# Epsilon inside ScalarE's logarithm, expert 0's weights ahead of a second copy of x, and the experts' sum turned earlier

## The chip, the cores and the metric

One core of one Trainium2 chip. The metric is the device time of one execution in microseconds, the median of several runs. Engines are written TensorE (PE in the profile), VectorE (DVE), ScalarE (ACT), GpSimd (POOL) and SyncE (SP). All instruction times are from one profiled execution of the kernel before.

## The reference

```python
x = x + xattn(layernorm(x), ctx, ctx, ...)      # x: 16 x 64 x 128, eps 1e-5
x = x + ffn(layernorm(x), ...)

def xattn(q, k, v, ...):                         # an mLSTM cell, 8 heads of 16
    ig, fg = [q,k,v] @ ig_k + ig_b, [q,k,v] @ fg_k + fg_b
    log_D = where(tril, cs[s] - cs[t] + ig[t], -inf)   # cs: running sum of log_sigmoid(fg)
    m = max(log_D);  C = (q k^T / sqrt(16)) * exp(log_D - m)
    h = (C / (max(|sum C|, exp(-m)) + 1e-6)) v
    return (h - mean) * rsqrt(var + 1e-6) * weight     # per head

def ffn(x, ...):
    n = layer_norm(x, g1, be1); x = x + n + (n @ mix_w + mix_b)
    n = layer_norm(x, g2, be2)                   # eps 1e-5
    comb = top-2 of softmax(n @ router_w), 8 experts
    return x + sum_e comb[e] * (silu(n @ w1[e] + b1[e]) @ w2[e] + b2[e])   # F = 512
```

Inverse square roots come in seven groups: the first norm, the heads' norm of two halves, the two norms after the attention (one group of 8 columns for each half, since a norm of a norm is written with a second scale and epsilon), and the norm of the mixed rows in two halves.

## The kernel before

The 1024 tokens are eight tiles of 128, handled as two halves of four. All dense products are in fp32r with a high and a low part of both factors: three matmuls of 128x512 for each 128x512 of output.

Every engine has an instruction list of its own, written by hand, with semaphores between them. The order in which an engine's steps stand in the code is the order in which they run.

- SyncE issues the loads in this order: x by time, the gates' kernels and biases, x2 (the second copy of x, called x in the profile, for the residual), expert 0's weights into `raw` slot 0 (`load_raw`, two DMAs), the vectors, the small weights, expert 1's weights. `load_next(2, 0)` waits until expert 0's weights have been split. ScalarE's queue issues the context. SyncE issues the four stores, two for each half, when `fin` of the half is there.
- VectorE, at the start: statistics of x (L584, L587), first inverse root, `qn` (L617), split of expert 0's weights into high and low part (L628, L624), input gates (L646), forget gates (L648, L654), running maxima, then `weigh` (L702) in turn with TensorE's `values` (L1151) and ScalarE's `decay` (L439).
- An inverse root: VectorE writes var*scale + eps to `rs_in`; ScalarE takes a logarithm of it (L375) and Exp with scale -0.5 (L377) as a guess; VectorE multiplies `rs_in` by -0.5 (L591) and does one Newton step (L597, L602, L603). VectorE's order is `heads_norm` (L755, L757, L758), `norms_stats` (L782, L786, L794, L795), `norms_out` (L805, L810), `mixed_stats` (L818), `mixed_out` (L827, L831). ScalarE then applies the norm (`centre`, L457), TensorE transposes (L1229), ScalarE copies with scale and shift (`affine_t`, L463), GpSimd makes the first norm's rows (`first_norm`, L340). TensorE adds these (L1244), the mixing product (L1248) and its bias (L1237), with filler matmuls of no use for the result (L1047) at fixed places, 19 of them behind the last `values`.
- The expert loop: 32 chunks of 128 hidden rows, four to an expert. `turn(g)` is the up product of chunk g + 2 (L1263, L1264, L1267) and the down product of chunk g (L1338 to L1340). ScalarE does Silu twice for each chunk (L520, L524), VectorE the low part (`h_low`, L898). When an expert is done, VectorE weighs its output (`weigh_y`, L954) and adds it to `acc` (`add_y`, L961).
- The end: `acc` (experts 0 to 6) is turned to tokens by `to_tokens`, four transposes for each half (L1404); half 0 ahead of chunk 31's down product, half 1 behind it. VectorE adds it to `base` (`base_add`, L1018). The last chunk is split in halves (L1010). Then the last expert's output is weighed (L1034), turned by TensorE and added (`result`, L1026), and stored (L292).

## Time and profile before

| | |
|---|---|
| three timed runs | 152.41, 153.44, 153.70 us; median 153.44 |
| the profiled execution | 152.56 us, its span 150.7 us |
| mean granted TensorE clock | 0.995 |
| busy share of the span | TensorE 93%, VectorE 80%, ScalarE 68%, GpSimd 7% |
| bytes moved by DMA | 10.86 MB |

The span is counted from the first to the last instruction of the profiled execution; its own time has 1.9 us more. A step of TensorE at full clock is about 0.23 us for one matmul of 128x512. A line of the timeline gives the start, the duration, the engine, the source line, the operation with its output and inputs, the count where equal ones are merged, and in brackets the idle time before it and what ended it. In the chain the first column is the start, the second how long the chain was in that piece.

### The profile page before, as it was taken

The page shows a single profiled execution, that of the slowest core. Times are in us where ns is not written, and L with a number is a line of the kernel's source. Part 1 is how long each engine was busy: PE and PEld are TensorE (multiplying, and loading weights), DVE is VectorE, ACT ScalarE, POOL GpSimd, SP SyncE. Part 2 cuts the span into 40 slices and gives each one's busy share as a digit, 9 for nine tenths or more (in the row PEclk, how much of TensorE's full clock was granted, in tenths as well). Part 3 has the DMA queues.
Part 4 walks back from the last instruction along what each step waited for, and adds up shares of the span by engine and source line. Part 5 has one row for each costly group of instructions (what it writes and reads, how often), then busy time and mean ns, then how long its engine had stood idle before and what let it go on. Part 6 is the DMA issues. An engine that isn't in the chain of part 4 may idle for free.

```text
span 150.7 us, 2769 instructions
## 1 busy us (share of the span) xinstructions
PE 140.2 (93%) x983; PEld 107.3 (71%) x983; DVE 120.4 (80%) x273; ACT 102.6 (68%) x146; POOL 10.0 (7%) x32
## 2 busy tenths in 40 slices
PE   7998889879998999999999999999999999999960
PEld 2477658557486688778878888888878888888840
DVE  6787896898887879979668878878968968969690
ACT  4869677633546799985688688687687787788400
POOL 6300000012344000000000000000000000000000
PEclk9999999999999999999999999999999999999997
DMA  3996500320000000003997400500500000000005
GB/s 84 257 240 170 141 4 0 82 64 4 0 0 2 0 0 4 0 0 80 461 431 289 139 5 0 139 0 0 139 0 0 0 0 0 0 0 7 0 0 139
DMA packets 11541, 10.86 MB, mean 72 GB/s; under 512 B 1749, under 2 KB 10242, under 8 KB 11274
## 3 DMA queue, kind: packets, MB, share of 16 engines
q1 hardware_dynamic: 10474, 10.19, 23.0%
q10 hardware_dynamic: 1056, 0.52, 1.3%
q8 instruction: 7, 0.11, 0.3%
q14 instruction: 4, 0.03, 0.1%
HBM read 10.15 MB, written 0.56 MB: 71 GB/s over the span
## 4 chain that ended last, share of the span: by engine, by line
PE 72%; DVE 13%; DMA 4%; ACT 3%; issue 2%; SPq 2%; POOL 1%; DVEq 0%; POOLq 0%
PE ps L1338 10%; PE ps L1263 10%; PE ps L1340 10%; PE ps L1264 10%; PE ps L1339 10%; PE ps L1267 10%; DMA gbias<-in_L_xattn_igate_bias 4%; PE ps L1151 3%; PE ps L1229 1%; DVE cmat L702 1%; PE ps L1404 1%; DVE st L782 1%; PE ps L1047 1%; PE ps L1256 1%; DVE h_f L768 1%
## 5 line engine op out<-in xcount | busy, mean ns | idle before, releaser
L520 ACT ACTIVATE h_f<-ps,b_now 128x1024 f32<-128x1024 f32 x30 | 33.7, 1124 | 18.1 <-PE ps L1267 18.1
L898 DVE TENSOR_TENSOR h_lo<-h_f,h_hi 128x1024 fp32r<-128x1024 f32 x30 | 36.7, 1223 | 7.5 <-ACT h_hi L524 7.4
L524 ACT ACTIVATE h_hi<-ps,b_now 128x1024 fp32r<-128x1024 f32 x30 | 33.5, 1115 | 0.0
L1338 PE MATMUL ps<-h_hi,w_hi 128*128 128x512 f32 x64 | 25.6, 401 | 0.0
L1263 PE MATMUL ps<-n_hi,w_hi 128*128 128x512 f32 x64 | 25.4, 396 | 0.0
L1340 PE MATMUL ps<-h_lo,w_hi 128*128 128x512 f32 x64 | 25.3, 396 | 0.0
L1264 PE MATMUL ps<-n_hi,w_lo 128*128 128x512 f32 x64 | 25.3, 395 | 0.0
L1339 PE MATMUL ps<-h_hi,w_lo 128*128 128x512 f32 x64 | 25.2, 393 | 0.0
L1267 PE MATMUL ps<-n_lo,w_hi 128*128 128x512 f32 x64 | 24.9, 389 | 0.0
L1340 PEld LDWEIGHTS ps<-h_lo,w_hi 128*128 128x128 f32 x64 | 12.0, 188 | 3.0
L1338 PEld LDWEIGHTS ps<-h_hi,w_hi 128*128 128x128 f32 x64 | 12.0, 188 | 2.9 <-DVE h_lo L898 0.2
L1267 PEld LDWEIGHTS ps<-n_lo,w_hi 128*128 128x128 f32 x64 | 12.0, 188 | 2.8
L1263 PEld LDWEIGHTS ps<-n_hi,w_hi 128*128 128x128 f32 x64 | 12.0, 188 | 2.8
L1264 PEld LDWEIGHTS ps<-n_hi,w_lo 128*128 128x128 f32 x64 | 12.0, 188 | 2.7
L1339 PEld LDWEIGHTS ps<-h_hi,w_lo 128*128 128x128 f32 x64 | 12.0, 188 | 2.6
L1151 PEld LDWEIGHTS ps<-v,cmat 128*64 128x64 f32 x128 | 7.8, 138 | 4.3 <-DVE cmat L702 2.5
L1151 PE MATMUL ps<-v,cmat 128*64 128x34 f32 x128 | 8.5, 225 | 2.3 <-DVE cmat L702 2.2
L624 DVE TENSOR_TENSOR w_lo<-raw,w_hi 128x1024 fp32r<-128x1024 f32 x8 | 9.7, 1218 | 0.0
L954 DVE SCALAR_TENSOR_TENSOR part_all<-ps,vecs_t,comb_all 128x1024 f32<-128x1024 f32 x6 | 7.7, 1279 | 0.8 <-PE ps L1340 0.8
L1047 PE MATMUL ps<-ident_bf 128*128 128x512 bf16 x31 | 7.9, 379 | 0.0
L1054 PE MATMUL ps<-warm_bf 128*128 128x512 bf16 x19 | 6.7, 526 | 1.1 <-DVE warm_bf L558 1.1
L375 ACT ACTIVATE rs_ln<-rs_in 128x8 f32<-128x8 f32 (+2 forms) x7 | 1.5, 212 | 8.8 <-DVE rs_in L795 4.1
(188 smaller groups left out, 189.5 us busy)
## 6 DMA issues: line engine op xcount, KB each, us to landing
raw<-in_L_ffn_w SPq DMA_DIRECT2D x16, 256.0 KB, 3.3
comb_all<-comb_dram SPq DMA_DIRECT2D x1, 3072.0 KB, 11.5
comb_all<-comb_dram SPq DMA_DIRECT2D x1, 1024.0 KB, 4.5
comb_all<-in_ctx ACTq DMA_DIRECT2D x2, 256.0 KB, 5.4
comb_all<-in_x SPq DMA_DIRECT2D x2, 256.0 KB, 4.7
x<-in_x SPq DMA_DIRECT2D x2, 256.0 KB, 5.7
out<-y SPq DMA_DIRECT2D x4, 128.0 KB, 2.5
onw<-n_L_xattn_outnorm_weight SPq DMA_DIRECT2D x1, 64.0 KB, 3.7
```

Source lines behind the costliest of these rows:

```text
L520: act.activation(h_f[:, g % 2, :], src, ACT.Silu, bias=bias)
L524: act.activation(h_hi[:, g % 4, :], src, ACT.Silu, bias=bias).then_inc(s["a_hi"], 1)
L624: dve.tensor_tensor(w_lo[:, slot, :], raw[:, slot, :], w_hi[:, slot, :].bitcast(F32), ALU.subtract).then_inc(s["wlo"], 1)
L898: dve.tensor_tensor(h_lo[:, g % 4, :], h_f[:, g % 2, :], h_hi[:, g % 4, :].bitcast(F32), ALU.subtract).then_inc(s["v_lo"], 1)
L1047: pe.matmul(ps[:, bank, :], ident_bf[:], ident_bf[:, None, :].to_broadcast([128, 4, 128]), start=True, stop=True)
L1151: m = pe.matmul(o, cmat[:, n % 2, h], v2[:, j, h], start=True, stop=True)
L1263: pe.matmul(o, hi, n2_hi[:, cols], start=True, stop=False)
L1264: pe.matmul(o, lo, n2_hi[:, cols], start=False, stop=False)
L1267: return pe.matmul(o, hi, n2_lo[:, cols], start=False, stop=True)
L1338: pe.matmul(o, hi, h_hi[:, g % 4, cols], start=(c == 0), stop=False)
L1339: pe.matmul(o, lo, h_hi[:, g % 4, cols], start=False, stop=False)
L1340: return pe.matmul(o, hi, h_lo[:, g % 4, cols], start=False, stop=(c == FC - 1))
```

## The change

- `rs_in` goes. ScalarE's logarithm reads the variance itself, with the scale as a number and epsilon as its bias from a new tile `eps` (128 x 3, three memsets of VectorE at the start). The norms of the attention's output need two logarithms for each half, with different scales and epsilons, then one Exp over both. VectorE computes -0.5*scale*var - 0.5*eps in one step (`minus_half`). The semaphore that ScalarE waits on is the variance's own; the second heads' step that it waited for falls away.
- SyncE issues expert 0's weights ahead of x2.
- The stores of rows 64 to 127 go out on ScalarE's queue, those of rows 0 to 63 on SyncE's.
- `to_tokens` of both halves of `acc` stands ahead of turn 6 (down product of chunk 30). VectorE does `base_add(0)` between the two halves of the last split and `base_add(1)` behind them, ahead of the last expert's weighing.

Call sites that only lose or gain an argument are left out of the diff below, and the semaphores' names.

```diff
@@ -42,7 +42,9 @@
 AHEAD, LAST = 3, NX * FC - 1
-RS_WRITTEN = [0, 1, 2, 4, 5, 7, 8, 9]
+EPS_LN, EPS_HEADS, EPS_TWICE = 0, 1, 2
+LN_DONE = [0, 1, 2, 4, 5, 7, 8, 9]
@@ -133,7 +135,7 @@
         cmat = sb("cmat", [128, 2, NH, S])
-        rs_in = sb("rs_in", [128, 7, 32])
+        eps = sb("eps", [128, 3])
         rs_ln = sb("rs_ln", [128, 7, 32])
         rs_0 = sb("rs_0", [128, 7, 32])
         rs_h = sb("rs_h", [128, 7, 32])
...
@@ -250,9 +252,9 @@
             for n, bias in ((0, fg_b), (1, ig_b)):
                 sp.dma_start(gbias[:, 8 * n:8 * n + 8],
                              bias.rearrange("(a h) -> a h", a=1).to_broadcast([128, NH])).then_inc(s["ld_gate"], 16)
+            load_raw(sp, 0, 0)
             for jp in range(2):
                 sp.dma_start(x2[64 * jp:64 * jp + 64], x2v[jp]).then_inc(s["ld_x2"], 16)
-            load_raw(sp, 0, 0)
             sp.dma_start(vecs[B1_AT:G1_AT, :], b1.rearrange("e (c f) -> (e c) f", f=128)).then_inc(s["ld_vecs"], 16)
             for n, v in enumerate((g1, be1, g2, be2)):
                 sp.dma_start(vecs[G1_AT + n:G1_AT + n + 1, :],
@@ -288,8 +290,7 @@
             for half in range(2):
                 h4 = slice(4 * half, 4 * half + 4)
                 sp.wait_ge(s["v_fin"], half + 1)
-                for jp in range(2):
-                    sp.dma_start(outv[jp, :, h4], fin[64 * jp:64 * jp + 64, h4]).then_inc(s["out_done"], 16)
+                sp.dma_start(outv[0, :, h4], fin[0:64, h4]).then_inc(s["out_done"], 16)
             sp.wait_ge(s["out_done"], 64)
...
@@ -369,14 +370,35 @@
                 act.activation(top_side[0:64, q], h8[0:64, :, None].to_broadcast([64, NH, S]), ACT.Copy
                                ).then_inc(s["c_sides"], 1)
-            def rsqrt_guess(u, k, n):
-                act.wait_ge(s["v_rs"], RS_WRITTEN[k])
-                act.activation(rs_ln[:, u, 0:n], rs_in[:, u, 0:n], ACT.Ln).then_inc(s["a_rs"], 1)
-                act.wait_ge(s["a_rs"], 2 * k - 1)
-                act.activation(rs_0[:, u, 0:n], rs_ln[:, u, 0:n], ACT.Exp, scale=-0.5).then_inc(s["a_rs"], 1)
-            rsqrt_guess(0, 1, NT)
+            def rsqrt_guess(k, u, *parts):
+                for at, src, scale, eps_at in parts:
+                    n = src.shape[-1]
+                    act.activation(rs_ln[:, u, at:at + n], src, ACT.Ln, bias=eps[:, eps_at:eps_at + 1], scale=scale
+                                   ).then_inc(s["a_rsln"], 1)
+                act.wait_ge(s["a_rsln"], LN_DONE[k])
+                act.activation(rs_0[:, u, 0:at + n], rs_ln[:, u, 0:at + n], ACT.Exp, scale=-0.5
+                               ).then_inc(s["a_rs"], 1)
+            def guess_heads(half, k):
+                act.wait_ge(s["v_hv"], half + 1)
+                rsqrt_guess(k, 1 + half, (0, hv[:, half], 1.0 / DH, EPS_HEADS))
+            def guess_norms(half, k):
+                act.wait_ge(s["v_mv1"], 8 * half + 8)
+                var = mv1[:, 4 * half:4 * half + 4, 1]
+                rsqrt_guess(k, 3 + half, (0, var, 1.0, EPS_LN), (4, var, 1.0 + 1e-5, EPS_TWICE))
+            def guess_mixed(half, k):
+                act.wait_ge(s["v_mv2"], 8 * half + 8)
+                rsqrt_guess(k, 5 + half, (0, mv2[:, 4 * half:4 * half + 4, 1], 1.0, EPS_LN))
+            act.wait_ge(s["v_small"], 8)
+            act.wait_ge(s["v_stats"], 2 * NT)
+            rsqrt_guess(1, 0, (0, mv[:, :, 1], 1.0, EPS_LN))
             for a in range(2):
                 act.wait_ge(s["t_ctx"], 4 * (a + 1))
                 act.activation(c_t[:, 4 * a:4 * a + 4].rearrange("p j b t -> p (j b t)"), ps[:, 2 + a, :],
@@ -465,7 +487,7 @@
             for n in range(NT):
                 if n == 6:
-                    rsqrt_guess(1, 2, 32)
+                    guess_heads(0, 2)
                 decay(n)
                 if n == 1:
                     place_v(1, 7)
@@ -482,20 +504,20 @@
                     q_diag(1, n - 2)
                 if n == 4:
                     squares(0)
-            rsqrt_guess(3, 3, 8)
+            guess_norms(0, 3)
...
@@ -551,6 +573,10 @@
                 act.wait_ge(s["t_up"], LAST + 1 + half)
                 act.activation(h_f[:, 1, cols], src, ACT.Silu, bias=bias)
                 act.activation(h_hi[:, 3, cols], src, ACT.Silu, bias=bias).then_inc(s["a_hi"], 1)
+            for half in range(2):
+                h4 = slice(4 * half, 4 * half + 4)
+                act.wait_ge(s["v_fin"], half + 1)
+                act.dma_start(outv[1, :, h4], fin[64:128, h4]).then_inc(s["out_done"], 16)
         @blk.vector
         def _(dve):
@@ -563,6 +589,8 @@
                 m = dve.memset(rank[:, e:e + 1], float(NX - e))
             m.then_inc(s["v_small"], 1)
             dve.memset(ones_row[:], 1.0).then_inc(s["v_small"], 1)
+            for at, value in ((EPS_LN, 1e-5), (EPS_HEADS, 1e-6), (EPS_TWICE, 1e-10)):
+                dve.memset(eps[:, at:at + 1], value).then_inc(s["v_small"], 1)
             for t in (ig_blk, nl_blk):
                 dve.memset(t[:], 0.0).then_inc(s["c_blkzero"], 1)
...
@@ -586,13 +614,14 @@
                 dve.wait_ge(s["v_stats"], j + 1)
                 dve.bn_aggr(mv[:, j], stats[:, j]).then_inc(s["v_stats"], 1)
-            def rsqrt_begin(u, n):
-                k.mark(dve.tensor_scalar(rs_h[:, u, 0:n], rs_in[:, u, 0:n], -0.5, None, ALU.mult))
+            def minus_half(u, at, var, scale, eps_now):
+                n = var.shape[-1]
+                k.mark(dve.tensor_scalar(rs_h[:, u, at:at + n], var, -0.5 * scale, -0.5 * eps_now, ALU.mult, ALU.add))
             def rsqrt_end(u, n, guess, dst, times=None):
-                dve.wait_ge(s["a_rs"], 2 * guess)
+                dve.wait_ge(s["a_rs"], guess)
                 r0 = rs_0[:, u, 0:n]
                 k.mark(dve.tensor_tensor(rs_t[:, u, 0:n], r0, r0, ALU.mult))
                 if times is not None:
@@ -605,9 +634,7 @@
             dve.wait_ge(s["v_stats"], 2 * NT)
-            dve.tensor_scalar(rs_in[:, 0, 0:NT], mv[:, :, 1], 1e-5, None, ALU.add).then_inc(s["v_rs"], 1)
-            dve.wait_ge(s["v_rs"], 1)
-            rsqrt_begin(0, NT)
+            minus_half(0, 0, mv[:, :, 1], 1.0, 1e-5)
             rsqrt_end(0, NT, 1, rstd[:])
             dve.wait_ge(s["v_newton"], 1)
             dve.scalar_tensor_tensor(out=mr0[:], in0=mv[:, :, 0], scalar=-1.0, in1=rstd[:], op0=ALU.mult,
@@ -747,18 +774,16 @@
                 k.wait()
                 k.mark(dve.tensor_tensor(rn2[:, half], rn[:, half], rn[:, half], ALU.mult))
-            def heads_norm(half, guess):
+            def heads_norm(half):
                 u = 1 + half
                 k.wait()
                 dve.wait_ge(s["a_usq"], 2 * half + 2)
                 k.then(dve.tensor_reduce(v16[:, half], usq[:, half].rearrange("p (c d) -> p c d", d=DH), axis=AX.X,
                                          op=ALU.add))
-                k.then(dve.tensor_tensor(hv[:, half], v16[:, half], rn2[:, half], ALU.mult))
-                dve.tensor_scalar(rs_in[:, u, :], hv[:, half], 1.0 / DH, 1e-6, ALU.mult, ALU.add
-                                  ).then_inc(s["v_rs"], 1)
-                dve.wait_ge(s["v_rs"], RS_WRITTEN[guess])
-                rsqrt_begin(u, 32)
+                dve.tensor_tensor(hv[:, half], v16[:, half], rn2[:, half], ALU.mult).then_inc(s["v_hv"], 1)
+                dve.wait_ge(s["v_hv"], half + 1)
+                minus_half(u, 0, hv[:, half], 1.0 / DH, 1e-6)
             def heads_scale(half, guess):
                 rsqrt_end(1 + half, 32, guess, hf[:, half], rn[:, half])
@@ -786,16 +811,13 @@
                     dve.bn_aggr(out[:, t], st[:, t]).then_inc(sem_v, 1)
                 dve.wait_ge(sem_v, 8 * half + 8)
-            def norms_stats(half, guess):
+            def norms_stats(half):
                 h4, u = slice(4 * half, 4 * half + 4), 3 + half
                 tile_stats(half, st1, mv1, [x_mid[:, t] for t in range(4 * half, 4 * half + 4)], s["v_mv1"])
-                dve.tensor_scalar(rs_in[:, u, 0:4], mv1[:, h4, 1], 1e-5, None, ALU.add).then_inc(s["v_rs"], 1)
-                dve.tensor_scalar(rs_in[:, u, 4:8], mv1[:, h4, 1], 1.0 + 1e-5, 1e-10, ALU.mult, ALU.add
-                                  ).then_inc(s["v_rs"], 1)
-                dve.wait_ge(s["v_rs"], RS_WRITTEN[guess])
-                rsqrt_begin(u, 8)
+                minus_half(u, 0, mv1[:, h4, 1], 1.0, 1e-5)
+                minus_half(u, 4, mv1[:, h4, 1], 1.0 + 1e-5, 1e-10)
             def norms_out(half, guess):
@@ -810,14 +832,12 @@
                         dve.tensor_scalar(nrow[:, t], x_mid[:, t], mv1[:, t, 0:1], r1[:, half, 1, i:i + 1],
                                           ALU.subtract, ALU.mult).then_inc(s["v_nrow"], 1)
-            def mixed_stats(half, guess):
+            def mixed_stats(half):
                 h4, u = slice(4 * half, 4 * half + 4), 5 + half
                 dve.wait_ge(s["t_z"], half + 1)
                 tile_stats(half, st2, mv2, [z_tile(t) for t in range(4 * half, 4 * half + 4)], s["v_mv2"])
-                dve.tensor_scalar(rs_in[:, u, 0:4], mv2[:, h4, 1], 1e-5, None, ALU.add).then_inc(s["v_rs"], 1)
-                dve.wait_ge(s["v_rs"], RS_WRITTEN[guess])
-                rsqrt_begin(u, 4)
+                minus_half(u, 0, mv2[:, h4, 1], 1.0, 1e-5)
             def mixed_out(half, guess):
...
@@ -1003,9 +1023,10 @@
                     add_y(last)
                     h_low(4 * last, 6)
-            dve.wait_ge(s["t_down"], LAST - 3)
-            for half in range(2):
+            def last_low(half):
                 cols = slice(512 * half, 512 * half + 512)
+                dve.wait_ge(s["t_down"], LAST - 3)
                 dve.wait_ge(s["a_hi"], LAST + 1 + half)
                 dve.tensor_tensor(h_lo[:, 3, cols], h_f[:, 1, cols], h_hi[:, 3, cols].bitcast(F32),
                                   ALU.subtract).then_inc(s["v_lo"], 1)
@@ -1021,12 +1042,15 @@
             def result(half):
                 h4 = slice(4 * half, 4 * half + 4)
-                dve.wait_ge(s["v_base"], 3 + half)
+                dve.wait_ge(s["v_base"], 4)
                 dve.wait_ge(s["t_fin"], half + 1)
                 dve.tensor_tensor(fin[:, h4], ps[:, 2 + half, :].rearrange("p (t e) -> p t e", e=E), base[:, h4],
                                   ALU.add).then_inc(s["v_fin"], 1)
+            last_low(0)
             base_add(0)
+            last_low(1)
+            base_add(1)
             dve.wait_ge(s["v_comb_e"], 2 * NX - 2)
             for half in range(2):
                 cols = slice(512 * half, 512 * half + 512)
@@ -1036,7 +1060,6 @@
                                          in1=comb_all[:, NX - 1, cols], op0=ALU.add, op1=ALU.mult
                                          ).then_inc(s["v_comb_e"], 1)
             result(0)
-            base_add(1)
             result(1)
         @blk.tensor
@@ -1404,14 +1427,15 @@
                     m = pe.transpose(ps[:, bank, token_tile(t)], src[:, 128 * t:128 * t + 128], ident[:])
                 m.then_inc(done, 1)
-            for g in range(7):
+            for g in range(6):
                 turn(NX * FC - 8, g)
             pe.wait_ge(s["v_comb_e"], 2 * NX - 2)
-            to_tokens(acc, 0, 6, s["t_acc"])
-            turn(NX * FC - 8, 7)
-            to_tokens(acc, 1, 7, s["t_acc"])
+            for half in range(2):
+                to_tokens(acc, half, 6 + half, s["t_acc"])
+            for g in (6, 7):
+                turn(NX * FC - 8, g)
             for half in range(2):
                 pe.wait_ge(s["v_comb_e"], 2 * NX - 1 + half)
                 to_tokens(part, half, 2 + half, s["t_fin"])
```

## Rows read from the trace of the kernel before

**Rows 1.** The page, part 1: busy time, share, instructions.

```profile
PE 140.2 (93%) x983; PEld 107.3 (71%) x983; DVE 120.4 (80%) x273; ACT 102.6 (68%) x146; POOL 10.0 (7%) x32
```

**Rows 2.** The chain, 8 to 20 us: start, us, what.

```profile
3.46 5.29 DMA gbias<-in_L_xattn_igate_bias
...
14.05 0.21 DVE ig_blk L646
```

**Rows 3.** The timeline, 0 to 16 us: start, us, engine, line, operation.

```profile
0.80 1.10 ACTq L361 DMA_DIRECT2D comb_all<-in_ctx  x2
...
0.81 1.00 SPq L246 DMA_DIRECT2D comb_all<-in_x  x2
...
1.24 0.19 DVE L563 MEMSET rank<- 128x1 f32 x8
...
3.93 1.39 SPq L254 DMA_DIRECT2D x<-in_x  x2
...
5.37 1.48 SPq L239 DMA_DIRECT2D raw<-in_L_ffn_w  x1
...
9.44 1.62 DVE L617 TENSOR_SCALAR comb_all<-comb_all,mv,rstd 128x128 f32<-128x128 f32 x6
...
12.18 0.69 DVE L628 TENSOR_SCALAR w_hi<-raw 128x1024 fp32r<-128x1024 f32 x1 [1.11 <-DMA raw<-in_L_ffn_w]
...
13.15 0.20 ACT L416 ACTIVATE absf<-ps 128x64 f32<-128x64 f32 x1
```

**Rows 4.** The instructions of L254, x's second copy: issue to landing.

```profile
DMA to landing us min/median/max: 5.3/5.7/6.2
```

**Rows 5.** The chain, 26 to 58 us.

```profile
30.88 0.19 DVE rs_in L758
...
36.08 0.08 DVE rs_in L795
...
43.30 0.17 DVE rs_in L794
...
43.82 0.22 ACT rs L377
```

**Rows 6.** The timeline, 42 to 48 us.

```profile
44.22 1.12 PE L1237 MATMUL ps<-mixb,ones_row 1*128 1x256 f32 x4
...
45.50 0.84 PE L1229 MATMUL ps<-ident,nrow 128*128 128x128 f32 x4 [0.15 <-ACT nrow L457]
...
46.38 0.78 ACT L463 ACTIVATE n_t<-ps,vecs_t 128x512 f32<-128x512 f32 x1 [0.64 <-PE ps L1229]
...
47.06 0.20 ACT L375 ACTIVATE rs_ln<-rs_in 128x4 f32<-128x4 f32 x1
```

**Rows 7.** The timeline from 141 us, then the page's DMA issues (part 6).

```profile
141.28 0.69 DVE L1010 TENSOR_TENSOR h_lo<-h_f,h_hi 128x512 fp32r<-128x512 f32 x1 [0.39 <-ACT h_hi L553]
...
142.03 0.60 PE L1404 MATMUL ps<-ident,usq 128*128 128x128 f32 x4
...
143.44 1.41 DVE L1034 SCALAR_TENSOR_TENSOR part_all<-ps,vecs_t,comb_all 128x512 f32<-128x512 f32 x2
...
145.73 2.67 SPq L292 DMA_DIRECT2D out<-y  x4
146.34 0.69 DVE L1026 TENSOR_TENSOR y<-ps,base 128x512 f32<-128x512 f32 x1
...
out<-y SPq DMA_DIRECT2D x4, 128.0 KB, 2.5
```

**Rows 8.** ScalarE's groups by form: count, busy us, mean ns, idle before.

```profile
L439 ACT ACTIVATE dec<-ps 128x512 f32<-128x512 f32 x8 | 4.7, 594 | 0.9 <-PE ps L1136 0.8
...
L552 ACT ACTIVATE h_f<-ps,b_now 128x512 f32<-128x512 f32 x2 | 1.4, 692 | 0.1
```

**Rows 9.** Stretches of 0.5 us, loads, then stores: engines' busy, PEclk, DMA share, GB/s.

```profile
3.50:4.00 0.50, 0.50 (x2) 0.15 (x1) 0.50 (x1) 0.48 (x2) 0.40 (x2) 1.00 1.15 345
...
147.20:147.70 0.50, 0.00 (x0) 0.00 (x0) 0.00 (x0) 0.00 (x0) 0.00 (x0) 1.00 0.82 184
```

More of the change, by code:

```diff
@@ L202, in build @@
             "p_wc p_xmid p_y0 wlo "
-            "v_first v_warm v_att v_stats v_rs v_proj  v_newton v_mr0 v_mr1 v_q v_chain v_ig v_neg v_nl "
+            "v_first v_warm v_att v_stats v_proj  v_newton v_mr0 v_mr1 v_q v_hv v_chain v_ig v_neg v_nl "
             "v_alo v_scan v_tops v_topside v_qd v_c v_small v_h8 v_mixw v_ucw v_nrm v_mv1 v_base v_mr2 v_nrow v_mv2 "
             "v_zn v_n2hi v_n2lo v_rt v_comb v_lo v_comb_e whi v_b1 v_fin v_combt "
-            "a_first a_q a_abs a_exp a_ln a_aparts a_aside a_qd a_v2 a_em a_dec a_usq a_rs a_qn a_nrow a_zn a_nt a_n2 a_rexp a_hi "
+            "a_first a_q a_abs a_exp a_ln a_aparts a_aside a_qd a_v2 a_em a_dec a_usq a_rsln a_rs a_qn a_nrow a_zn a_nt a_n2 a_rexp a_hi "
             "a_vecs a_id a_ct "
@@ L484, in _ @@
                     squares(0)
-            rsqrt_guess(3, 3, 8)
+            guess_norms(0, 3)
             squares(1)
-            rsqrt_guess(2, 4, 32)
+            guess_heads(1, 4)
             act.wait_ge(s["v_mr1"], 1)
@@ L490, in _ @@
             affine_t(0, n_t, G1_AT, s["t_nrow"], s["a_nt"])
-            rsqrt_guess(4, 5, 8)
+            guess_norms(1, 5)
             act.wait_ge(s["v_mr1"], 2)
@@ L494, in _ @@
             affine_t(1, n_t, G1_AT, s["t_nrow"], s["a_nt"])
-            rsqrt_guess(5, 6, 4)
+            guess_mixed(0, 6)
             act.wait_ge(s["v_mr2"], 1)
             centre(zn, [z_tile(t) for t in range(4)], mr2, r2, 4, s["a_zn"])
-            rsqrt_guess(6, 7, 4)
+            guess_mixed(1, 7)
             affine_t(0, n2, G2_AT, s["t_n2"], s["a_n2"])
@@ L868, in _ @@
             weigh(4)
-            heads_norm(0, 2)
+            heads_norm(0)
             weigh(5)
@@ L874, in _ @@
             dve.wait_ge(s["p_xmid"], 1)
-            norms_stats(0, 3)
+            norms_stats(0)
             heads_centre(1)
-            heads_norm(1, 4)
+            heads_norm(1)
             norms_out(0, 3)
@@ L880, in _ @@
             second_heads_add()
-            norms_stats(1, 5)
+            norms_stats(1)
             norms_out(1, 5)
-            mixed_stats(0, 6)
+            mixed_stats(0)
             mixed_out(0, 6)
-            mixed_stats(1, 7)
+            mixed_stats(1)
             mixed_out(1, 7)
```

## The prediction

> **What bounds the kernel now.** I read the page first, then the chain that ended last, then the timeline of each stretch where the change touches the chain. TensorE is busy for 93% of the span [rows 1], and from about 52 us on the chain is nothing but its matmuls, up to the end of the last expert. The change touches none of the expert loop, so it can gain only ahead of it, where the chain hops between engines, and behind it, in the last 9 us. Ahead of it the chain leaves the gates' biases, whose DMA lands at 8.75, and at 14.05 reaches VectorE's copy of the input gates (ig_blk) [rows 2]. From there to 52 us short dependent steps alternate with TensorE filler. The end is the result of the second half (146.34), its two stores and the barrier. The profiled execution took 152.56 us for a span of 150.7; the three timed runs gave 152.41, 153.44 and 153.70. I take the mean of all four, 153.03, as the level from which the sum is subtracted.
>
> **Expert 0's weights ahead of x's second copy.** In [rows 3] SP issues the second copy of x at 3.93 (two DMAs), then the weights at 5.37. VectorE is through with q's normalisation at 9.44 + 1.62 = 11.06 and idles 1.11 us until the weights land; it splits them from 12.18 and is at ig_blk at 14.05 [rows 2], 1.87 us later. With the queue turned round the weights take x's two places, and the second copy's landing times bound theirs: issue plus 5.3 to 6.2 us [rows 4], so 9.9 to 10.8. Both are 512 KB in all. VectorE would then start the split at about 10.9 (its own norm ends some 0.2 earlier, below) and be free at 12.8. What is late next is ScalarE's absf, which ends at 13.15 + 0.20 = 13.35 [rows 3], and which starts only after the chain from the gates' biases. So ig_blk starts at 13.40 instead of 14.05: a gain of 0.65. From there every step up to the first fillers depends on its predecessor, and no DMA is due, so the whole 0.65 is kept. If the weights land no sooner than now, it is 0. The second copy, now behind, would land near 12 and is wanted at 33. The weights of expert 2 follow VectorE's split and start 1.3 earlier; nobody waits for them. The gates' small loads are issued before either pair; I take their landing as unchanged, 0.4 us either way being my allowance.
>
> **Epsilon into the logarithm.** Seven groups on VectorE lose their "add epsilon"; the logarithm reads the variance itself, and VectorE computes -0.5(var + eps) beside it. On the start's norm this gives 0.2, which the gates' chain hides (it only serves the split above). For the heads each half loses one dependent step, 0.19 and a 0.02 wait: 0.21 [rows 5]. In the norms of half 0 the two epsilon steps (the second 0.08 of chain time at 36.08, behind the first) and the halving become two steps, one step of 0.17 (as at 43.30) and a wait fewer: 0.2. VectorE's own path is thus 0.21 + 0.2 + 0.21 = 0.62 ahead when it is at the norms of half 1 (43.30). But TensorE does not follow so far. Its 19 fillers start when the last values product is done, and that lies behind the first 0.21 alone; it then runs without a pause to the end of the mixing bias, 44.22 + 1.12 = 45.34, and waited 0.15 for nrow at 45.50 [rows 6]. Afterwards it is free at 45.13 and nrow is there before. The four transposes took 0.84 with a stall for the next row; four unhindered ones take 0.60 [rows 7]. So they end at 45.74 instead of 46.34, and the affine copy (46.38) moves by 0.60.
>
> Against this stands the price of a bias read from memory. In the norms the variance needs two logarithms with different scale and epsilon where one instruction of 8 columns did before. [rows 8]: Exp of 128x512 without a bias tile takes 594 ns, Silu of the same size with one 692, so about 0.1 more. For half 1 the stretch from the variance to the Exp is 0.52 now (43.30 to 43.82) [rows 5]; with 0.2 until the second logarithm, 0.3 for it and a short wait it is about 0.53, no gain there, but nrow is still some 0.1 ahead of TensorE. For the mixed norm of half 0 the logarithm follows ScalarE's affine copy (47.06, 0.20) [rows 6] and becomes 0.30, on the chain: 0.60 - 0.10 = 0.50 is left. The last one lies beside the transposes and five fillers of half 0 and costs at most a few hundredths. The middle gives 0.50; bounds 0.21 (only the first step reaches TensorE) and 0.80 (no price for the bias, all stalls gone).
>
> The Trainium skill has the same price in ScalarE: Activation LUTs, What ACT_TABLE_LOAD costs: each per-partition pointer operand adds about 93 ns, and two instructions back to back overlap by about as much. It speaks against this edit, and the trace's 98 ns agrees. By its own figures seven logarithms (nine instructions) would lose 0.8 us in all; only the one or two on the chain count here.
>
> The three memsets of epsilon cost what eight did together, 0.19 [rows 3], at most; they run before x has landed.
>
> **The end.** The sum over experts is turned to tokens in eight transposes ahead of down 30; it was four ahead of down 31 and four behind it. They wait for VectorE's add, which comes right behind the split that down 29 waits for and is shorter than down 29, so it is done. TensorE reaches the end of its last matmul 0.44 later (four transposes, 0.60 less their overlap). VectorE does base_add(0) between the two last splits: the second split (141.28, 0.69) [rows 7] moves some 0.8 back, and its matmuls, the last three, move 0.44 back from 143.3; it would end near 142.8, a us before them, so nothing waits. The two final products (143.44, 1.41) [rows 7] end at 144.85 + 0.44 = 145.29. Then four transposes, 0.05 + 0.60 + 0.05, and result(1) starts at 146.0 instead of 146.34 because base_add(1) is no longer between: 0.3 earlier. result(0) is 0.35 later. The stores: SP issued four one behind another, 2.67 in all with the wait, 0.62 to 0.66 each; each landed 2.5 after its issue [rows 7]. Now each half's two go out on two queues at once, which takes 0.65 from the last issue. At the start ScalarE's and SP's queue issued in parallel, 1.10 and 1.00 for two each [rows 3], so the issues do not hold each other up. Whether the data move faster is the open point. While stores flow they make 184 GB/s at an engine share of 0.82; loads on two queues made 345 at 1.15 [rows 9]. If stores scale with the share to 1.15, they make some 260, the 512 KB take 2.0 instead of 2.9, and after a first store 0.35 later the end is 0.55 earlier. If they stay at today's pace, the end is 0.35 later than now; with no data limit at all it is 0.95 earlier. I take 0.55, as two queues in flight are the nearer row.
>
> The Trainium skill has a rule here that would give the end against the change: DMA: Bandwidth & Descriptors, Issuing engines are not separate DMA queues: DMAs from several engines run on the same 16 engines and interleave; only the issuer's time is saved. The trace has shares above 1 with two queues, which speaks for some gain; no row shows stores on two.
>
> **The sum.** 0.65 + 0.50 + 0.55 = 1.70. 153.03 - 1.70 = 151.3 us. Against the profiled execution alone it is 150.9.
>
> **The rivals.** (a) The stores are bound by the DMA engines, whose share of 0.82 over the whole flow speaks for it. Then the last part gives 0 to -0.35 instead of 0.55, the total is 0.8 to 1.15, and the time 152.0. (b) The reordered load does not arrive earlier: the first weight DMA now takes 1.48 to issue, against about 0.7 for x's [rows 3], and if that is a property of the load and not of its place in the queue, it lands at 11.5 or later. The total is 1.05 to 1.3 and the time 151.9. (c) More than forecast: the gates' loads land up to 0.4 earlier without x's 512-byte runs behind them and the stores are free; total 2.2 to 2.6, time 150.6. (d) Slower: the weights' packets get ahead of the gates' 32-byte ones. Place: the DMA before 8.75. 512 KB at 345 GB/s are 1.5 us, and all the chain waits for them; the earlier split is then worth nothing. The time changes by +1.5 - 0.50 - 0.55 = +0.45 and, if (a) holds too, by +1.35: 153.5 to 154.4. It decides from a delay of 1.05. Against it: x's packets were in the same place and did not do so. That the edits do nothing at all would need a fourth condition, TensorE's fillers swallowing every gain; the 0.15 wait before nrow speaks against it.
>
> **How the numbers follow.** Forecast 0.47, (a) 0.24, (b) 0.11, (c) 0.12, (d) 0.06. The range: (c)'s upper side, 153.03 - 2.6 = 150.4, less the scatter of a median, to (a) from the highest level of the runs, 153.44 - 0.8: 150.1 to 152.8. The one per cent bound, about what these runs can tell from no change, is 1.53 us. Of the forecast six tenths lie beyond it, nearly all of (c), and a small share of (a) and (b) by scatter: 0.47 x 0.6 + 0.12 + 0.08 = 0.48, rounded up to 0.50 for what I have bounded cautiously. Slower by over 1% is part of (d), 0.05. The rest, 0.45, is no visible change.
>
> **What would show it.** Of the changed kernel: the wait of w_hi on the raw load gone and ig_blk at 13.4; the gates' biases still at about 8.75; the affine copy of half 1 about 1.25 before 46.38, and its logarithm near 0.30; the first expert matmul about 1.15 earlier; the last matmul to fin 0.3 shorter; a last issue about 1 us nearer to the last matmul, and landing times above 2.5 if the data limit. What would make it wrong: gates' loads that move, a price of the bias other than 0.1, stores that share one limit.

## The result, and the profile after

| | before | changed |
|---|---|---|
| median of 21 runs | 153.58 us | 151.62 us |
| ratio, 95% interval | | 0.988, 0.985 to 0.991 |
| profiled execution, its span | 152.56, 150.7 us | 151.71, 150.0 us |
| executions with a mean granted clock of 0.99 or more | 18 of 62 | 13 of 21 |
| median of these alone | 152.41 us | 151.28 us |

The kernel is 1.2% faster. Both kernels have executions in which TensorE's granted clock falls for a while (experiments, below), and the last two rows leave these out, to show what the edits do by themselves: 1.13 us. (The 62 are the executions of the kernel before that ran beside the experiments, on three chips.) The median span of the executions left is 150.4 us before and 149.5 changed, so both profiled executions (150.7 and 150.0) are slower than most of their kind; only one of the changed kernel's 13 is longer than the profiled one.

The changed kernel's page, part 1:

```profile
span 150.0 us, 2769 instructions
...
PE 140.1 (93%) x983; PEld 107.4 (72%) x983; DVE 119.0 (79%) x269; ACT 103.2 (69%) x148; POOL 10.0 (7%) x32
```

The start, from its timeline; these rows answer to [rows 2] and [rows 3]:

```profile
3.93 0.43 SPq L241 DMA_DIRECT2D raw<-in_L_ffn_w  x1
...
8.09 0.22 POOL L335 TENSOR_TENSOR wc<-wg 128x16 f32<-128x16 f32 x1 [2.48 <-DMA gbias<-in_L_xattn_igate_bias]
...
10.71 0.69 DVE L655 TENSOR_SCALAR w_hi<-raw 128x1024 fp32r<-128x1024 f32 x1
...
12.74 0.33 SPq L241 DMA_DIRECT2D raw<-in_L_ffn_w  x1
...
13.11 0.48 DVE L673 TENSOR_SCALAR ig_blk<-ps 64x64 f32<-64x64 f32 x2 [0.45 <-ACT absf L438]
...
15.16 0.97 PE L1142 MATMUL ps<-comb_all,c_t 32*64 32x128 f32 x47
...
17.19 0.48 PE L1142 MATMUL ps<-comb_all,c_t 32*64 32x128 f32 x17 [1.06 <-issue]
...
19.50 0.69 DVE L729 TENSOR_TENSOR cmat<-ps,dec 128x512 f32<-128x512 f32 x1 [1.00 <-ACT dec L461]
```

and from the timeline of the kernel before:

```profile
19.64 0.69 DVE L702 TENSOR_TENSOR cmat<-ps,dec 128x512 f32<-128x512 f32 x1
...
52.44 0.48 PE L1263 MATMUL ps<-n_hi,w_hi 128*128 128x512 f32 x1
```

The weights are issued at 3.93 and x's second copy after them. The gates' biases, issued at the same time as before, land 0.5 and 0.8 sooner: GpSimd's sum of their kernels (wc), at 8.88 before, stands at 8.09. VectorE splits the weights at 10.71 without a wait and reaches ig_blk at 13.11, 0.94 ahead of [rows 2]. But TensorE's 64 score matmuls (L1142) break off after 47, stand idle for 1.06 us with "issue" as the reason, that is for nothing that another engine owes, and go on at 17.19. The first product on VectorE (cmat), 19.64 in the kernel before, comes at 19.50. Of 0.94 us 0.14 is left in this execution.

The middle, from the timeline, for [rows 5] and [rows 6]:

```profile
30.75 0.32 ACT L377 ACTIVATE rs_ln<-hv,eps 128x32 f32<-128x32 f32 x1 [1.40 <-DVE hv L784]
...
42.64 0.47 ACT L377 ACTIVATE rs_ln<-mv,eps 128x4 f32<-128x4 f32 x2
...
43.15 0.21 ACT L380 ACTIVATE rs<-rs_ln 128x8 f32<-128x8 f32 x1
...
44.94 0.73 PE L1252 MATMUL ps<-ident,nrow 128*128 128x128 f32 x4
...
45.71 0.78 ACT L485 ACTIVATE n_t<-ps,vecs_t 128x512 f32<-128x512 f32 x1 [0.64 <-PE ps L1252]
...
46.39 0.28 ACT L377 ACTIVATE rs_ln<-mv,eps 128x4 f32<-128x4 f32 x1
...
51.85 0.48 PE L1286 MATMUL ps<-n_hi,w_hi 128*128 128x512 f32 x1
```

The logarithm of 4 columns takes 0.28 with a bias tile and took 0.20 without. For the norms of half 1 two logarithms take 0.47 from 42.64 and Exp starts at 43.15. TensorE's transposes (44.94, 0.73) stall for less than before (0.84). The affine copy of half 1 is at 45.71, before at 46.38: 0.67 earlier, 0.53 of it made behind cmat. The first expert matmul is at 51.85, 0.59 earlier than 52.44: 0.14 from ahead of cmat, 0.45 from behind it. In the expert loop nothing moves against it.

The end, from the timeline, then two stretches of 0.5 us (columns: busy of the engines, PEclk, DMA share, GB/s), then the page's DMA issues (last column: us to landing), for [rows 7] and [rows 9]:

```profile
140.04 1.03 PE L1427 MATMUL ps<-ident,usq 128*128 128x128 f32 x8
...
141.35 0.68 DVE L1031 TENSOR_TENSOR h_lo<-h_f,h_hi 128x512 fp32r<-128x512 f32 x1
...
143.28 1.41 DVE L1058 SCALAR_TENSOR_TENSOR part_all<-ps,vecs_t,comb_all 128x512 f32<-128x512 f32 x2 [0.64 <-PE ps L1363]
...
144.85 1.35 DVE L1047 TENSOR_TENSOR y<-ps,base 128x512 f32<-128x512 f32 x2 [0.16 <-PE ps L1427]
145.56 1.33 SPq L293 DMA_DIRECT2D out<-y  x2
145.57 1.61 ACTq L579 DMA_DIRECT2D out<-y  x2
```

```profile
147.00:147.50 0.50, 0.00 (x0) 0.00 (x0) 0.00 (x0) 0.00 (x0) 0.00 (x0) 1.00 0.93 159
...
148.50:149.00 0.50, 0.00 (x0) 0.00 (x0) 0.00 (x0) 0.00 (x0) 0.00 (x0) 1.00 1.06 298
```

```profile
out<-y SPq DMA_DIRECT2D x2, 128.0 KB, 2.8
out<-y ACTq DMA_DIRECT2D x2, 128.0 KB, 3.2
```

Eight transposes stand together at 140.04. VectorE's last products start at 143.28; taken from the first expert matmul that is 0.43 later, as four more transposes ahead must give. The result of half 1 ends at 144.85 + 1.35 = 146.20 instead of 147.03, so 0.24 earlier by the same count. The first stores start at 145.56: 93.71 after the first expert matmul instead of 93.29, 0.42 later. From the first issue to the end of the span it is 4.44 us instead of 4.97, 0.53 less. The whole end gives 98.15 instead of 98.26: 0.11.

### The profile page after: what moved, and what is told of

It is laid out like the page before. It is cut to its first block, busy times and chain, and to the rows that moved or that the text cites. A ratio compares the mean times of both kernels' runs of the same rounds, so it can differ in the third digit from the quotient of the medians.

```text
span 150.0 us, 2769 instructions
## 1 busy us (share of the span) xinstructions
PE 140.1 (93%) x983; PEld 107.4 (72%) x983; DVE 119.0 (79%) x269; ACT 103.2 (69%) x148; POOL 10.0 (7%) x32
## 4 chain that ended last, share of the span: by engine, by line
PE 89%; DVE 4%; ACT 2%; issue 2%; DVEq 0%
PE ps L1286 10%; PE ps L1287 10%; PE ps L1361 10%; PE ps L1363 10%; PE ps L1290 10%; PE ps L1362 10%; PE ps L1174 6%; PE ps L1070 5%; PE ps L1077 4%; PE ps L1252 2%; PE ps L1091 2%; PE ps L1260 1%; DVE cmat L729 1%; PE ps L1154 1%; PE ps L1098 1%
## 5 line engine op out<-in xcount | busy, mean ns | idle before, releaser
L542 ACT ACTIVATE h_f<-ps,b_now 128x1024 f32<-128x1024 f32 x30 | 33.7, 1124 | 18.2 <-PE ps L1290 18.2
L729 DVE TENSOR_TENSOR cmat<-ps,dec 128x512 f32<-128x512 f32 x8 | 5.4, 688 | 2.4 <-ACT dec L461 2.1
```

Of the source, the lines that this page charges most:

```text
L542: act.activation(h_f[:, g % 2, :], src, ACT.Silu, bias=bias)
```

## The experiments

Each is the kernel before or the changed one with the edits named. "At full clock" is the median over executions with a mean granted clock of 0.99 or more, with their number. (In runs 5, 6, 8 and 12 six more, at 0.988 and 0.989, have a span at most 0.2 us above the median of these, so their clock counts as not fallen below.) The kernel before has 152.41 (18 of 62). It ran beside each group: on the first chip (runs 1 to 4) it has 152.33 (5 of 23), on the second (runs 5 to 8) 152.43 (11 of 28), on the third (runs 9 to 12) 152.78 and 153.15 (2 of 11).

| run | kernel | median, us | at full clock |
|---|---|---|---|
| 1 | loads turned round | 153.24 | 152.01 (5 of 12) |
| 2 | the same, expert 2's load held | 153.08 | 151.79 (3 of 12) |
| 3 | changed, held | 152.02 | 151.08 (3 of 6) |
| 4 | epsilon only | 151.55 | 151.55 (6 of 6) |
| 5 | before, filled | 152.42 | 152.28 (7 of 12) |
| 6 | loads turned round, filled | 152.19 | 152.19 (10 of 12) |
| 7 | changed, filled | 151.57 | 151.57 (11 of 11) |
| 8 | changed, held, filled | 151.08 | 151.02 (4 of 6) |
| 9 | turning only | 152.74 | one execution |
| 10 | stores only | 156.15 | one, at a mean clock of 0.947 |
| 11 | changed, old load order | 151.08 | 151.08 (6 of 6) |
| 12 | changed, held, filled, stores on SyncE | 151.38 | 151.38 (4 of 6) |

**Runs 1, 2 and 3: the load order and what stops TensorE.** Run 1 is only this edit:

```diff
+            load_raw(sp, 0, 0)
             for jp in range(2):
                 sp.dma_start(x2[64 * jp:64 * jp + 64], x2v[jp]).then_inc(s["ld_x2"], 16)
-            load_raw(sp, 0, 0)
```

Runs 2 and 3 add a hold to the loads-only and to the changed kernel:

```diff
+            sp.wait_ge(s["t_qk"], 1)
             load_next(2, 0)
```

> The kernel before with only the load order turned round. Prediction's theory: VectorE reaches ig_blk at 13.1 to 13.4 instead of 14.05 and all of it is kept, so the first expert matmul is 0.65 to 0.9 earlier. Rival (instruction supply of TensorE): the weights of expert 2, asked for 1.3 earlier, run beside TensorE's instruction load of 14 to 15 us; TensorE stops about 1 us inside the 64 score matmuls at about 16, and the first expert matmul is only 0 to 0.2 earlier; ratio 0.997 to 1.0 instead of 0.994.

> As the run before, with the load of expert 2's weights held until the first scores are done (about 15.5 us). If the stop of TensorE comes from this load beside the instruction load, it is gone and the first expert matmul is 0.65 to 0.9 earlier than in the kernel before. If the stop comes from reaching the score matmuls earlier, or from x's second copy, it stays about 1 us long.

> The changed kernel with the same hold. If the hold takes the stop away: about 0.8 to 1.0 us less than the changed kernel, ratio to before 0.981 to 0.984. If not: the changed kernel's 0.988.

At full clock, against the kernel before on the same chip, the load order alone gives 0.3 and with the hold 0.5; the changed kernel with the hold has 0.2 less than the changed kernel without (whose chip isn't on record), where 0.8 to 1.0 was expected. The medians of runs 1 to 3 are of five, three and three executions. In the profiled execution of run 1 TensorE's stop in the scores was 0.25 us though nothing was held, not the 1 us of the rival; in run 2 and run 3 there was none, so these three don't settle what stops TensorE. Their cmat came at 18.74, 18.96 and 18.91, 0.68 to 0.90 ahead of the kernel before. Their first expert matmuls can't be compared with it, as the clock fell in all three profiled executions. Runs 5 to 8, below, have pairs at full clock.

**Run 4: epsilon only.** The changed kernel with the old load order, old stores and old end.

> Only epsilon inside the logarithm. Prediction's theory: heads' first half 0.21 earlier, affine copy of half 1 about 0.5 to 0.6 earlier, first expert matmul 0.45 to 0.5 earlier, logarithms about 0.1 longer; ratio 0.997. Rival: ScalarE's second logarithm eats the step and the gain is 0.2 or less.

Its timeline, affine copy and first expert matmul:

```profile
45.75 0.78 ACT L486 ACTIVATE n_t<-ps,vecs_t 128x512 f32<-128x512 f32 x1 [0.64 <-PE ps L1246]
...
51.89 0.48 PE L1280 MATMUL ps<-n_hi,w_hi 128*128 128x512 f32 x1
```

0.55 earlier than 52.44, where 0.50 was predicted; the rival of 0.2 falls. Of the 0.55, 0.11 lies ahead of cmat (19.53), and there profiled executions differ by as much without this edit (19.41 to 19.64 at full clock in the old load order). From cmat on it is 0.45, and that is the same everywhere: cmat to the first expert matmul takes 32.79 to 32.81 us in the four full-clock profiled executions without this edit, 32.33 to 32.36 in the six with it. At full clock, against the kernel before on the same chip, the time is 0.78 less and the span 0.5 (149.8 for 150.3); the rest lies outside the span and stays unexplained. None of its 6 executions had a fallen clock, where the kernel before, beside it on the same chip, had one in 18 of 23.

**Runs 5 to 8: the clock.** In run 1's profiled execution TensorE stood idle for 0.86 us ahead of the last two values products, and then:

```profile
33.03 2.70 PE L1151 MATMUL ps<-v,cmat 128*64 128x34 f32 x32 [0.86 <-DVE cmat L702]
...
35.66 6.65 PE L1047 MATMUL ps<-ident_bf 128*128 128x512 bf16 x19
```

```profile
33.00:34.00 1.00, 0.97 (x16) 0.97 (x18) 0.76 (x2) 0.00 (x0) 0.78 (x1) 0.84 0.00 0
...
36.00:37.00 1.00, 1.00 (x4) 0.38 (x3) 0.97 (x5) 0.71 (x2) 0.00 (x0) 0.50 0.00 0
...
40.00:41.00 1.00, 1.00 (x5) 0.41 (x4) 0.86 (x3) 1.00 (x3) 1.00 (x3) 0.74 0.00 0
```

The rows are the values product and the 19 fillers (timeline), then the clock in three stretches of 1 us. The granted clock goes from 1.00 to 0.50 (2.4 to 1.2 GHz) at about 33.7, 0.7 us after the end of this idle time, and is back at about 40.5. The 19 fillers take 6.65 us for 4.28. In the profiled executions of runs 2, 3 and 10 it falls at about 35.2, 34.2 and 35.7, which is 1.9, 1.2 and 0.7 us after the same idle time (0.85 us in run 3). In run 10 it had fallen once before, from about 11.8 to 18.6. Where it fell in the executions that weren't profiled isn't on record. The profiled execution of the kernel before has the same 0.86 us and keeps its clock:

```profile
33.93 1.85 PE L1151 MATMUL ps<-v,cmat 128*64 128x34 f32 x32 [0.86 <-DVE cmat L702]
```

The Trainium skill says in TensorE: Matmul & The Clock Gate, Part 1, that the hardware sets the clock by how busy TensorE has been lately; the two levels agree, and the fillers' own work didn't keep it up here. So the fillers were put where the idle time is:

```diff
             for n in range(NT):
...
+                if n == 6:
+                    pe.wait_ge(s["a_dec"], NT)
+                    keep_busy(3, 1)
                 values(n)
```

> The kernel before with three filler matmuls of no use for the result in TensorE's idle 0.86 us ahead of the last two values products. Clock theory: the granted clock no longer falls between 33 and 40 us; every execution is at 0.99 or above and the median falls by 1.0 to 1.5 us to about 152.4, with the full-clock level unchanged at 152.3. Rival (the clock falls whatever the work): the same share of executions below 0.99 as before, 18 of 23, and no change of the median.

> The same filler with the load order turned round. Prediction's theory: against the filled kernel before, the first expert matmul is 0.65 to 0.9 earlier. Rival (TensorE's instructions arrive at a time of their own): TensorE stops about 1 us in the score matmuls in some executions, and the median gains only 0.2 to 0.3.

> The changed kernel with the filler. Clock theory: all executions at 0.99 or above, median about 151.2, the level of its own full-clock executions; against the filled kernel before about 1.1 less. If the clock were not the filler's matter, the median would stay at 151.6 with some executions at 153.

> The changed kernel with the filler and with expert 2's load held until the first scores are done. If that load is what stops TensorE in the score matmuls: no stop, and 0.3 to 0.9 less than the filled changed kernel (150.3 to 150.9). If the stop is only a matter of being early: the same stop and the same time.

Run 5's timeline shows the three fillers end just ahead of the product:

```profile
32.88 0.82 PE L1047 MATMUL ps<-ident_bf 128*128 128x512 bf16 x3
...
33.81 1.85 PE L1151 MATMUL ps<-v,cmat 128*64 128x34 f32 x32
```

The clock counts as fallen where its mean is under 0.99 and the span is at least 0.9 us above the full-clock median of the same kernel and chip. That is left in 3 of 12, 1 of 12, 0 of 11 and 1 of 6 executions of runs 5 to 8, and in none of 6 of run 12. Without the fillers the kernel before had it in 17 of 28 beside runs 5 to 8 and run 1 in 7 of 12, so the two old kernels go from 24 of 40 to 4 of 24. With epsilon in the logarithm and the new load order it goes from 11 of 27 (the changed kernel and run 3) to 1 of 23. The kernel before gains 1.15 in the median by three fillers that compute nothing, and its full-clock level hardly changes (152.28 for 152.43). All of this gain lies in how often the clock falls. The rival falls; "every execution" was too much: three executions of run 5 still had it. They may be falls at another place, as run 10 has one, but no trace shows them. The changed kernel's clock fell in none of the 11 executions of run 7, but its median hardly moves (151.57, where 151.2 was expected). Its spans are in two groups: five from 149.0 to 149.4, six from 149.8 to 150.3.

Run 6 against run 5 is the load order alone, at full clock and on one chip. Run 5, then run 6:

```profile
19.52 0.69 DVE L702 TENSOR_TENSOR cmat<-ps,dec 128x512 f32<-128x512 f32 x1
...
52.32 0.48 PE L1267 MATMUL ps<-n_hi,w_hi 128*128 128x512 f32 x1
```

```profile
18.93 0.69 DVE L702 TENSOR_TENSOR cmat<-ps,dec 128x512 f32<-128x512 f32 x1
...
51.74 0.48 PE L1267 MATMUL ps<-n_hi,w_hi 128*128 128x512 f32 x1
```

cmat is 0.59 earlier and the first expert matmul 0.58: here the prediction's 0.65 was nearly kept, without a hold, with a stop of 0.24 us in the scores. But the median at full clock is only 0.1 less (152.19 for 152.28) and that of the spans 0.25, as the rival had it: the gain isn't there in every execution.

Run 8, changed and held, against run 7: in run 7's profiled execution the stop in the scores is 1.32 us and the first expert matmul at 52.13. In run 8:

```profile
13.12 0.47 DVE L674 TENSOR_SCALAR ig_blk<-ps 64x64 f32<-64x64 f32 x2 [0.46 <-ACT absf L439]
...
15.18 1.40 PE L1143 MATMUL ps<-comb_all,c_t 32*64 32x128 f32 x64
...
16.67 0.33 SPq L241 DMA_DIRECT2D raw<-in_L_ffn_w  x1
...
18.60 0.69 DVE L730 TENSOR_TENSOR cmat<-ps,dec 128x512 f32<-128x512 f32 x1
```

The 64 score matmuls run through in 1.40 us, the load of expert 2 starts behind them at 16.67, and cmat is at 18.60 instead of 19.50 in the changed kernel. Its first expert matmul is at 50.94. The span is 149.1 to 149.4 in five of six, which is the shorter of run 7's two groups; the median is 0.5 less than run 7's, as expected, though not as low as the 150.3 to 150.9 that was forecast. The DMA queue of TensorE's instruction load (q8: packets, MB, share of the 16 engines' time in the stretch) shows a difference. The changed kernel, 14 to 15 us:

```profile
q8 instruction: 1, 0.02, 10.6%
```

and run 8, 13 to 14 us:

```profile
q8 instruction: 1, 0.02, 5.8%
```

The load is one packet: 10.6% of 16 engines over 1 us is 1.7 us for it in the changed kernel, beside the weights of expert 2 (issued at 12.74 and 13.11), and 5.8% is 0.9 us in run 8, without them. Run 7 had 11.3%. All twelve other profiled executions had a share of 5.8 to 7.1% and a stop of 0 to 0.25 us; these two had 1.06 and 1.32. So a slow instruction load goes with the long stop in every trace. That the weights make it slow is less sure. None of the four held executions (runs 2, 3, 8 and 12) had it, but of the four unheld ones with the new order two hadn't either: in runs 1 and 6 the weights were issued at 12.77 and 12.97, the share was 6.4% and the stop 0.25 and 0.24. The hold is shown to keep the span in the shorter group in the five undisturbed executions of run 8, against five of eleven in run 7; why only some unheld executions have the slow load stays open.

**Runs 9, 10 and 12: the end.**

> Only the earlier turning of the experts' sum, stores as before. Read from the first expert matmul, so that the start does not matter: last product of VectorE 0.44 later, result of the second half 0.24 earlier, but the four stores, one behind another from a first issue 0.35 to 0.4 later, end 0.3 to 0.4 later. The prediction had the result 0.3 earlier and did not price this part without the second queue.

> Only the stores on two queues. If the issues are the limit the end comes 0.65 earlier from the first matmul on; if the data are, not at all. From the changed kernel's rows (landing 2.7 to 3.3 instead of 2.5) I expect 0.1 to 0.5.

> The changed kernel with expert 2's load held, the three fillers, and all four stores on SyncE's queue. Against its twin with two queues (span 149.1 to 149.4): if the second queue saves issue time, 0.4 to 0.6 more span (149.6 to 149.9); if the DMA engines are the limit either way, the same span.

Run 9 (PE's and VectorE's edits of the end on the kernel before), last products, results, stores:

```profile
143.66 1.41 DVE L1038 SCALAR_TENSOR_TENSOR part_all<-ps,vecs_t,comb_all 128x512 f32<-128x512 f32 x2 [0.64 <-PE ps L1343]
...
145.24 1.34 DVE L1027 TENSOR_TENSOR y<-ps,base 128x512 f32<-128x512 f32 x2 [0.16 <-PE ps L1407]
145.96 2.66 SPq L292 DMA_DIRECT2D out<-y  x4
```

The first expert matmul was at 52.20, so the results end 0.21 earlier, but the stores' train starts 0.47 later, and the span's end comes 0.34 later. Run 10 (stores only, one execution whose clock fell twice, the last time until about 42.6, well ahead of the loop) has 98.06 us from the first expert matmul to the end, 0.20 less than before. The changed kernel, with both, has 98.15. So the early turning shows no gain beside the second queue either; spans are read to 0.1 us, and a small loss fits as well. Run 12 is run 8 with the stores back on SyncE:

```profile
144.13 1.35 DVE L1045 TENSOR_TENSOR y<-ps,base 128x512 f32<-128x512 f32 x2 [0.16 <-PE ps L1429]
144.85 2.67 SPq L295 DMA_DIRECT2D out<-y  x4
```

The results end at the same distance from the first expert matmul as in run 8 (94.4), and the end of the span comes 4.32 us behind them, in run 8 3.80. Behind the early turning the second queue is worth 0.5 in the profiled executions and 0.4 in the median spans at full clock (149.65, 149.25, on two chips).

**Run 11: the changed kernel with the old load order.**

```diff
             for jp in range(2):
                 sp.dma_start(x2[64 * jp:64 * jp + 64], x2v[jp]).then_inc(s["ld_x2"], 16)
+            load_raw(sp, 0, 0)
```

(and without the line ahead of it)

> The changed kernel with the old load order. If the load order gives 0.2 to 0.3 at full clock, as in its run alone, this is at 151.5 to 151.6 at full clock instead of 151.3, and TensorE doesn't stop in the score matmuls. If it gives the predicted 0.65: 151.9.

It isn't slower than the changed kernel (151.08 at full clock, the other 151.28), and its clock fell in none of 6. Both expectations missed: it was to be at 151.5 or more, and without a stop. On this chip the weights landed at 11.7 even in the old order, and TensorE had a short stop too:

```profile
11.71 0.69 DVE L655 TENSOR_SCALAR w_hi<-raw 128x1024 fp32r<-128x1024 f32 x1 [0.87 <-DMA raw<-in_L_ffn_w]
...
16.75 0.48 PE L1142 MATMUL ps<-comb_all,c_t 32*64 32x128 f32 x17 [0.24 <-issue]
```

The first expert matmul was at 51.39, ahead of the changed kernel's 51.85. So beside the other two edits no run shows that the new load order without the hold is worth anything; that it is worth nothing isn't shown either, as the chip of the changed kernel isn't on record, and the old order had its weights sooner on this one (ig_blk at 13.58, on the others at 13.93 to 14.07).

## Why the prediction came out, step by step

The time (151.3 forecast, 151.62 measured) and the sign are right, but only in part for the reasons given. One of the three terms held, two were too large, and the clock, which stood in no step, makes up for them in the median: that the number came so near is in part luck. By its terms the change was to give 1.70; at full clock it gives 1.13.

- **Expert 0's weights first, 0.65.** The wait went and ig_blk came 0.94 earlier, 0.29 of it because the gates' loads landed sooner (case (c) had allowed 0.4). Then the step "no DMA is due, so the whole 0.65 is kept" failed. TensorE's own instruction load was due; it was slow, and 0.80 of the 0.94 was lost at the scores. In the profiled execution 0.14 is left. The prediction says of the weights of expert 2 that they start 1.3 earlier and that nobody waits for them; that they slowed the instruction load is the likely reason, not a shown one. The loss isn't there in every execution: run 6's profiled one kept 0.58, and what the median span leaves for this edit is an estimate of 0.3 (0.9 less 0.45 and 0.11). Rival (b) had the size right by another way: the load did arrive, its issue took 0.43 and not 1.48. Rival (d) was wrong in sign.
- **Epsilon, 0.50.** Right: 0.45 behind cmat, in the changed kernel (0.59 less 0.14) and in all others with it. The price of the bias is 0.08 to 0.10 for each logarithm, and TensorE's fillers swallowed part of VectorE's lead as worked out. For half 1's norms the logarithm also waited for ScalarE's affine copy, which the prediction had left out; TensorE was the later one anyway.
- **The end, 0.55.** It gave 0.11. The result came 0.24 earlier (0.3 forecast) and the first store 0.42 later (0.35). The flow term was mis-sized: 0.53 for 0.9. Each landing grew from 2.5 to 2.8 on SyncE's queue and 3.2 on ScalarE's, and the rate started at 159 GB/s and reached 298 in the last full stretch, where the prediction took 260 throughout. By the Trainium skill's rule (DMA: Bandwidth & Descriptors, Issuing engines are not separate DMA queues) a second issuer saves only the issue time, 0.65 by the prediction's own count. The second queue was worth 0.20 alone and 0.5 behind the early turning, so not more than that; yet the flow itself was faster too, up to 298 GB/s for at most 207 on one queue. With stores on one queue the early turning is a loss of 0.34.
- **The clock** stood in no step. At full clock the change gives 1.13 us: the median span is 0.9 shorter (150.4 and 149.5), and 0.2 more are outside it. The medians of all executions differ by 1.96. The clock fell in 8 of the changed kernel's 21; of the kernel before, 14 of its 21 executions lie above 153.4 us and the other 7 at or under 152.42, so its median is that of an execution with a fallen clock and the changed kernel's isn't. The level of 153.03 from which the sum is subtracted mixed the two kinds as well. The experiments show that filling the idle time takes most of the falls away. Why the kernels with epsilon in the logarithm lose the clock less often (0 of 12 with the old load order, 11 of 27 with the new, against 44 of 62 and 16 of 24 without it) isn't settled: their idle time before the last values products is 0.84 us, against 0.86.

## What to carry to other kernels

Before a load is moved forward, look at which loads follow it through a wait, and at what they may run into: the engines' own instruction loads take time of the same DMA engines and nobody waits for them by name. Holding a load that isn't urgent behind the step that is showed no cost here, and the spans stayed together. Look at the granted clock of each execution before comparing medians: three filler matmuls in an idle stretch of under a microsecond took 1.15 us off the median of the kernel before, as much as all the edits give at full clock. One profiled execution can be an unusual one; compare its span with the median of the others. When stores form a train, it is the first one's start and the flow that set the end, not the last result.

## What the runs showed of the hardware

- TensorE stopped for 1.06 and 1.32 us inside 64 equal matmuls in the two profiled executions whose instruction load of 0.02 MB had 10.6 and 11.3% of the DMA engines' time for 1 us; in the twelve with 5.8 to 7.1% it stopped for 0 to 0.25. In two of these twelve the weights of expert 2 were issued as early as in the two slow ones.
- The clock fell in 44 of 62 executions of one program, and the others kept it. In the four profiled executions that show it, it fell to half 0.7 to 1.9 us after an idle stretch of 0.86 us (0.85 in run 3), and once elsewhere. On one chip it fell in 17 of 28 executions, and with three fillers in the idle stretch in 3 of 12.
- The gates' biases (two loads of 4 KB) landed 4.4 to 4.9 us after their issue in the eight profiled executions with the weights behind them in the queue, and 5.0 to 5.6 in the six with x's second copy behind them.
- Stores on two queues reached 298 GB/s at a share of 1.06; on one they made 184 at 0.82 before, and 184 to 207 at 1.01 to 1.03 in run 12.

The best version is the changed kernel with the hold and the fillers, 151.08 us, or 151.02 at full clock; the changed kernel with the old load order has the same time, on the third chip where the other ran on the second.
